# Expert phase of a four-layer transformer kernel on sorted tiles of tokens, with indexed DMAs around it

## The chip, the core and the metric

The kernel runs on one core of a Trainium2 chip. The time is the device time of one execution in microseconds (us). Five engines work side by side, each through its own instruction queue: TensorE (PE) does matrix products and transposes, VectorE (DVE), ScalarE (ACT) and GpSimd (POOL) do elementwise work, and SyncE (SP) issues DMAs. They hand work over through semaphores. Before each matmul stands a load of its stationary operand (PEld), which overlaps the matmul ahead of it.

## What is computed

The input x is 32 sequences of 64 tokens with 256 features, so 2048 tokens. Four layers follow one another: gated cross attention with a feed-forward part, a memory gate, a layer with two experts, and a second gated cross attention with a feed-forward part. The part that the change touches most is the end of the third layer:

```python
vm = vm.at[:, :-1].set((tt[:, :-1] == 1) & (tt[:, 1:] == 1))
...
mi = rms_norm(hidden_states, ln_post_attn_w)
v_out = jax.nn.silu(mi @ v_gate) * (mi @ v_up) @ v_down
l_out = jax.nn.silu(mi @ l_gate) * (mi @ l_up) @ l_down
hidden_states = hidden_states + jnp.where(vm, v_out, l_out)
```

`vm` says for each token which of two experts it belongs to. Gate and up weights are 256x688, down weights 688x256.

## The kernel before

The program runs eight phases one after another: `gated_attention` (0), `feed_forward` (1), `memory_gate` (2), `self_attention` (3), `cross_attention` (4), `experts` (5), `gated_attention` (6) and `feed_forward` (7), with a `setup` ahead of them. `end_phase` puts a barrier of all engines between two phases. All of x stays in SBUF, as 16 tiles of 128 tokens (`core.x`, two more tiles are padding). Every phase walks over 8 blocks of two tiles (256 tokens). Its first and last steps are written out, and the steps between are a hardware loop, on each engine (`sweep`). Within an engine the order of work is the order in which the code stands.

Each fp32 operand of a product is split into a high part of type fp32r and a low part, and `three` (L445 to L447) issues the three matmuls high-high, high-low and low-high. While a phase runs, SP loads the raw weights of the following one into `w_raw`, one chunk a block (L266), and POOL splits the chunk (L277, L279). `keep_clock` (L459) issues matmuls whose result nobody reads.

**Expert phase.** Both experts are computed for all tokens. The normalised rows are multiplied once by `vm` and once by `not_vm` (L337, L338), so that a row is zero for the expert it doesn't belong to. These two copies are joined along the contraction, which is so four chunks of 128 deep (XC = 4) instead of two. For one block TensorE does 8 transposes (L371), then `down` of the block before and `up` of this block. `up` goes over six chunks of the hidden width (116 or 114 wide) and twice (gate, up) over four contraction chunks, so 6 x 2 x 4 x 3 = 144 matmuls with 256 moving columns. `down` is 2 x 6 x 3 = 36 matmuls with 512 moving columns, since both experts' down weights stand side by side. ACT computes silu (L2218), DVE the product (L2230) and the high part (L2233), POOL the low part (L2160). `add_experts` (L1494, L1499) adds the two halves of the result, masked again, to x.

**Neighbours.** In `cross_attention` a step on DVE holds two softmax tiles, and POOL does the next block's norm, the split of the following weights, and the two divisions of the softmax (L506, 1024 columns each). DVE adds the block's result to x (L2085), one step late. In `gated_attention` POOL does, in a step: norm, two copies of the context (L764), the split of weights (L277, L279), the low part of the block after (L402), and two divisions (L506). In the setup DVE makes `vm` and `not_vm` (L671 to L674), the low part of the context (L678), and the low part of three quarters of the first weights (L684); it is the last engine at work there.

## Time and profile before

| what | us |
|---|---|
| median of 3 runs (lowest, highest) | 1287.29 (1285.61, 1288.05) |
| the profiled execution, its own time | 1286.81 |
| its span in the trace | 1285.0 |
| expert phase, from the first DVE instruction to that of the next phase | 219.71 |

The profiled execution took 1.81 us more than its span, and the median is 2.29 us more than the span. The expert phase is taken from the timeline of VectorE (750.63 to 970.34 us). In the rows further down, a line of a timeline gives start, duration, engine, line of the kernel, operation, operands (written first, then read) and, in square brackets, how long the engine had been idle and what released it. A name such as `psum<-p_xh,w_h` means that the operation writes psum and reads the other two.

### The profile page before, as it was taken

Reading aid. Unit: us, or ns where it says so; the run is one execution under the profiler, and the core shown is the slowest. Engines: PE = TensorE matmul, PEld = TensorE weight load, DVE = VectorE, ACT = ScalarE, POOL = GpSimd, SP = SyncE. Lnnn points to the kernel's source line nnn. Section 1 sums busy time; section 2 is a strip of 40 time slices with the busy share of each in tenths; the row PEclk is TensorE's granted clock in tenths of the full one; section 3 lists DMA queues with packets and bytes.
Section 4 is the critical chain, followed back from the end, with each engine's and each line's share of the span. In section 5 each row is a group of like instructions: output and inputs, shape, how many; then the busy total and the mean of one; then the engine's idle time right before and its main releaser. Section 6 shows DMA issues by size and latency. Waiting matters only on the chain. (4 is left out here: it accounts for less than half of the span.)

```text
span 1285.0 us, 34069 instructions
## 1 busy us (share of the span) xinstructions
PE 1187.6 (92%) x13230; PEld 1031.6 (80%) x13230; DVE 775.9 (60%) x1524; ACT 539.4 (42%) x1067; POOL 434.3 (34%) x591
## 2 busy tenths in 40 slices
PE   4999999999897898888788889999998999998998
PEld 4899998899787566665455569999996999997998
DVE  5654554566387668777588944554444556444765
ACT  3655655222343355454466621111114665563322
POOL 3443333111244242433466623333332433431000
PEclk8999999999899999999899999999999999999999
DMA  6121122000000000000111100000000312211000
GB/s 220 44 74 49 41 55 60 9 8 5 25 25 17 4 3 3 2 3 1 35 35 34 34 14 13 14 23 12 12 12 13 80 41 55 67 41 33 18 24 24
DMA packets 47929, 41.14 MB, mean 32 GB/s; under 512 B 3400, under 2 KB 41488, under 8 KB 47760
## 3 DMA queue, kind: packets, MB, share of 16 engines
q1 hardware_dynamic: 47648, 40.52, 11.3%
q8 instruction: 28, 0.46, 0.2%
q14 instruction: 13, 0.11, 0.0%
q10 hardware_dynamic: 240, 0.06, 0.0%
HBM read 21.69 MB, written 2.10 MB: 19 GB/s over the span
## 5 line engine op out<-in xcount | busy, mean ns | idle before, releaser
L445 PE MATMUL psum<-p_xh,w_h 128*128 128x256 f32 (+2 forms) x912 | 258.4, 283 | 5.1 <-DVE p_xl L412 2.2
L447 PE MATMUL psum<-p_xh,w_l 128*128 128x256 f32 (+2 forms) x912 | 255.9, 281 | 0.0
L446 PE MATMUL psum<-p_xl,w_h 128*128 128x256 f32 (+2 forms) x912 | 255.7, 280 | 0.0
L506 POOL TENSOR_TENSOR p_e<-p_e,p_inverse 128x1024 f32<-128x1024 f32 x64 | 122.2, 1909 | 248.5 <-DVE p_inverse L502 248.5
L445 PEld LDWEIGHTS psum<-p_xh,w_h 128*128 128x128 f32 (+2 forms) x912 | 167.8, 184 | 10.1 <-DVE p_xl L412 3.6
L446 PEld LDWEIGHTS psum<-p_xl,w_h 128*128 128x128 f32 (+2 forms) x912 | 167.8, 184 | 0.6
L447 PEld LDWEIGHTS psum<-p_xh,w_l 128*128 128x128 f32 (+2 forms) x912 | 167.9, 184 | 0.0
L486 DVE TENSOR_REDUCE p_top<-psum 128x16 f32<-128x1024 f32 x64 | 77.9, 1217 | 128.7 <-PE psum L852 123.4
L445 PE MATMUL psum<-w_h,p_hid_h 128*128 128x256 f32 (+1 forms) x352 | 111.9, 318 | 0.0
L446 PE MATMUL psum<-w_l,p_hid_h 128*128 128x256 f32 (+1 forms) x352 | 109.8, 312 | 0.0
L447 PE MATMUL psum<-w_h,p_hid_l 128*128 128x256 f32 (+1 forms) x352 | 109.7, 312 | 0.0
L527 ACT ACTIVATE p_pt<-psum 128x512 f32<-128x512 f32 x128 | 70.2, 594 | 78.3 <-PE psum L518 78.3
L445 PE MATMUL psum<-w_h,p_oh 128*128 128x256 f32 (+1 forms) x304 | 94.8, 312 | 0.8 <-DVE p_ol L540 0.8
L1156 ACT ACTIVATE p_hid<-psum 128x512 f32<-128x512 f32 x64 | 38.3, 598 | 126.0 <-PE psum L447 126.0
L2218 ACT ACTIVATE p_silu<-psum 114x256 f32<-114x256 f32 (+1 forms) x48 | 18.4, 384 | 171.4 <-PE psum L447 171.4
L459 PE MATMUL psum<-causal,ident_b 128*128 128x512 bf16 x286 | 79.0, 419 | 12.0 <-PEq L212 12.0
L446 PE MATMUL psum<-w_l,p_oh 128*128 128x256 f32 (+1 forms) x304 | 89.9, 296 | 0.0
L447 PE MATMUL psum<-w_h,p_ol 128*128 128x256 f32 (+1 forms) x304 | 89.8, 296 | 0.0
L491 DVE TENSOR_TENSOR p_e<-psum,p_top 128x1024 f32<-128x1024 f32 x64 | 78.3, 1224 | 8.9 <-DVE p_top L486 2.4
L518 PE MATMUL psum<-cols,p_e 128*128 128x128 f32 x512 | 70.6, 279 | 13.8 <-POOL p_e L506 10.1
L518 PEld LDWEIGHTS psum<-cols,p_e 128*128 128x128 f32 x512 | 55.4, 141 | 33.9 <-DVE x L1499 9.7
L500 DVE TENSOR_REDUCE p_total<-p_e 128x16 f32<-128x1024 f32 x64 | 77.4, 1210 | 7.0 <-ACT p_e L496 6.7
(200 smaller groups left out, 2861.8 us busy)
## 6 DMA issues: line engine op xcount, KB each, us to landing
p_vals<-p_staged SPq DMA_DIRECT2D x64, 256.0 KB, 4.4
w_raw<-in_w SPq DMA_DIRECT2D x24, 256.0 KB, 3.6
w_raw<-in_w SPq DMA_DIRECT2D x8, 536.0 KB, 3.6
w_raw<-in_w SPq DMA_DIRECT2D x8, 384.0 KB, 3.3
raw_w<-in_w SPq DMA_DIRECT2D x4, 512.0 KB, 7.4
out<-x SPq DMA_DIRECT2D x8, 256.0 KB, 2.1
x<-in_x SPq DMA_DIRECT2D x1, 1792.0 KB, 13.6
raw_w<-in_w SPq DMA_DIRECT2D x1, 1024.0 KB, 15.2
```

The lines of the kernel that those rows point to most:

```text
L445: pe.matmul(out, sh, mh, start=start, stop=False)
L446: pe.matmul(out, sh, ml, start=False, stop=False)
L447: return pe.matmul(out, sl, mh, start=False, stop=stop)
L459: pe.matmul(core.psum[:, bank, :], core.ident_b[:, :], wide(core.causal[:, :], 1, 8), start=True, stop=True)
L486: dve.tensor_reduce(self.top[:, k, :], self.scores(k), AX.X, ALU.max).then_inc(self.top_done, 1)
L491: dve.tensor_tensor(self.e[:, k], self.scores(k), wide(self.top[:, k, :], 2, SEQ), ALU.subtract)\
L500: dve.tensor_reduce(self.total[:, k, :], self.e[:, k], AX.X, ALU.add).then_inc(self.total_done, 1)
L506: pool.tensor_tensor(self.e[:, k], self.e[:, k], wide(self.inverse[:, k, :], 2, SEQ), ALU.mult)\
L518: done = pe.transpose(core.psum[:, ring.bank(job), q * P:(q + 1) * P], soft.e[:, k, 2 * pair:2 * pair + 2, :], core.col("ident"))
L527: act.activation(pt[:, k, 4 * i:4 * i + 4, :], core.psum[:, ring.bank(job), :], ACT.Copy)\
L1156: act.activation(hid[:, 2 * i:2 * i + 2, :], psum[:, ring.bank(job), :], ACT.Gelu).then_inc(ring.empty_of(job), 1)
L2218: act.activation(silu[0:size, f % 2, :], psum[0:size, ring_g.bank(job), 0:BLK], ACT.Silu).then_inc(silu_done, 1)
```

## The change

**Sorting, in the setup.** The tokens get a rank each. Tokens of the first expert come first, those of the second start at the next multiple of 128, so that each of `SORTED` = 17 tiles belongs to one expert. The ranks are made by prefix sums: seven small matmuls on TensorE and 13 small operations on DVE. `rank` holds each token's row, `pick` each tile's expert (0 or 1).

**Blanking, in phase 1.** SP writes 17 tiles of zeros to the DRAM array `sorted_in`, behind the first load of weights.

**Scatter, in phase 4.** POOL sends the rows of each finished tile of x to their rank in `sorted_in`, with an indexed DMA per tile (16 in all), two blocks late. POOL's steps are written out now, not looped. The last four are issued after the last division, two of them behind the last sum.

**Expert phase.** SP waits for all 16 scatters, then loads the sorted rows back into `core.x` in four DMAs. Each tile goes only through the weights of its expert. Now the tokens are the stationary operand and the weights the moving one. The weight address holds a register, which TensorE loads from `pick` (`value_load`). `up` is, for a tile, 2 halves x 2 x 2 x 3 = 24 matmuls with 346 or 342 moving columns; the hidden rows are turned by 6 transposes (`turn_hidden`); `down` is 18 matmuls with 256 moving columns. DVE and ACT do silu, product, high and low part for half the hidden width at a time, out of PSUM. The sum is done for a whole tile by one operation. SP stores each tile to `sorted_out`. All engines' steps are written out for 17 tiles.

**Gather, in phase 6.** POOL waits for all 17 stores and brings each block's rows back to the order of the tokens by two indexed DMAs; DVE waits for them ahead of each block's norm. POOL's steps are written out.

```diff
+SORTED = TILES + 1
...
+        self.rank = sb("rank", [P, TILES], I32)
+        self.pick = sb("pick", [P, SORTED], I32)
...
+        self.sorted_in = nc.dram_tensor("sorted_in", (SORTED * P, D), F32).ap()
+        self.sorted_out = nc.dram_tensor("sorted_out", (SORTED * P, D), F32).ap()
...
+            dve.wait_ge(rows_made, 5)
+            dve.tensor_copy(is_v[:, 0:TILES], core.vm[:, 0:TILES]).then_inc(types_set, 1)
+            dve.tensor_copy(is_o[:, 0:TILES], core.not_vm[:, 0:TILES]).then_inc(types_set, 1)
+            dve.tensor_scalar(later[:, :], row[:, :], table("tcol"), None, ALU.is_gt).then_inc(types_set, 1)
+            dve.tensor_scalar(thr[:, :], row[:, 0:SORTED], float(P), None, ALU.mult).then_inc(types_set, 1)
...
+            dve.wait_ge(summed, 1)
+            dve.tensor_copy(totals[:, :, :], core.psum[:, 5, 0:2 * P]).then_inc(total_kept, 1)
+            dve.wait_ge(summed, 2)
+            chained(dve.tensor_copy(count[:, :], core.psum[:, 6, 2 * TILES:2 * TILES + 1]))
+            chained(dve.tensor_scalar(sel[:, :], thr[:, :], count[:, 0:1], None, ALU.is_lt))
+            dve.tensor_scalar(core.pick[:, :], sel[:, :], -1.0, 1.0, ALU.mult, ALU.add).then_inc(ranked, 1)
+            chained(dve.tensor_reduce(base[:, :], sel[:, :], AX.X, ALU.add))
+            chained(dve.tensor_scalar(base_rows[:, :], base[:, :], float(P), None, ALU.mult))
+            chained(dve.tensor_tensor(rank_v[:, :], core.psum[:, 6, 0:TILES], core.vm[:, 0:TILES], ALU.mult))
+            chained(dve.scalar_tensor_tensor(rank_o[:, :], core.psum[:, 6, TILES:2 * TILES], base_rows[:, 0:1], core.not_vm[:, 0:TILES],
+                                             ALU.add, ALU.mult))
+            dve.tensor_tensor(core.rank[:, :], rank_v[:, :], rank_o[:, :], ALU.add).then_inc(ranked, 1)
...
+            def gather(t):
+                if n == 0:
+                    return
+                if t == 0:
+                    pool.wait_ge(core.expert_stored, 16 * SORTED)
+                else:
+                    pool.wait_ge(gathered, 16 * BT * t)
+                for i in range(BT * t, BT * t + BT):
+                    at = core.rank[:, min(i, TILES - 1):min(i, TILES - 1) + 1]
+                    pool.indirect_dma_start(core.x[:, i, :], None, core.sorted_out[:, :],
+                                            bass.IndirectOffsetOnAxis(ap=at, axis=0)).then_inc(gathered, 16)
...
+                gather(0)
                 bring_mask(0)
+                gather(1)
                 norm.invert(pool, 0)
                 bring_context(0)
+                gather(2)
...
+                if isinstance(u, int) and u + 2 <= NB:
+                    gather(u + 2)
...
+            def rows_here(t):
+                if n != 0:
+                    dve.wait_ge(gathered, 16 * BT * (t + 1))
...
+                    for r in range(SORTED):
+                        sp.dma_start(core.sorted_in[r * P:(r + 1) * P, :], core.x[:, TILES, :]).then_inc(blanked, 16)
...
+            def scatter(t):
+                pool.wait_ge(ring2.empty_of("cd"), ring2.drained("cd", t))
+                for i in range(BT * t, BT * t + BT):
+                    pool.indirect_dma_start(core.sorted_in[:, :], bass.IndirectOffsetOnAxis(ap=core.rank[:, i:i + 1], axis=0),
+                                            core.x[:, i, :], None).then_inc(core.scattered, 16)
...
+                if t >= 2:
+                    scatter(t - 2)
...
+            scatter(NB - 2)
+            scatter(NB - 1)
...
+            def store(r):
+                sp.wait_ge(added, r + 1)
+                sp.dma_start(rows_out[:, r, :], core.x[:, r, :]).then_inc(core.expert_stored, 16)
+            sp.wait_ge(core.scattered, 16 * TILES)
+            for (a, b), done in zip(GROUPS, landed):
+                sp.dma_start(core.x[:, a:b, :], rows_in[:, a:b, :]).then_inc(done, 16)
+            following.load(sp, 0)
+            for r in range(SORTED):
+                if r % 2 == 0 and r // 2 + 1 < NB:
+                    following.load(sp, r // 2 + 1)
+                store(r)
...
+            norm.invert(pool, 0)
+            for t in range(1, PAIR_TILES):
+                norm.invert(pool, t)
+                following.split(pool, t - 1, started)
...
+            def up(r, e, h):
+                t, k = r // BT, r % BT
+                if h == 0 and k == 0:
+                    pe.wait_ge(ring_x.empty_of("xt"), ring_x.drained("xt", t))
+                if r:
+                    pe.wait_ge(hid_done[h], r)
+                for i, bank in enumerate((G_BANK[h], U_BANK[h])):
+                    for c in range(DC):
+                        at = bass.ds(e * (2 * DC * MOE_FF) + (c * 2 * MOE_FF + i * MOE_FF + HALF_OFF[h]), HALF_COLS[h])
+                        done = three(pe, psum[:, bank, 0:HALF_COLS[h]], [x[:, t % 2, c, tile(k)] for x in (xh, xl)],
+                                     [w[:, at] for w in gu], c == 0, c == DC - 1)
+                done.then_inc(up_done[h], 1)
+            def turn_hidden(r, h):
+                pe.wait_ge(hid_done[h], r + 1)
+                if r:
+                    pe.wait_ge(low_done[h], r)
+                for j, f in enumerate(chunks(h)):
+                    done = pe.transpose(psum[0:F_SIZES[f], H_BANK[h], tile(j)], hid[:, F_OFF[f]:F_OFF[f] + F_SIZES[f]],
+                                        core.col("ident"))
+                done.then_inc(hid_turned[h], 1)
+            def down(r, e):
+                if r:
+                    pe.wait_ge(added, r)
+                for f, size in enumerate(F_SIZES):
+                    if f % HALF == 0:
+                        pe.wait_ge(low_done[f // HALF], r + 1)
+                    at = bass.ds(e * D + f * 2 * D, D)
+                    done = three(pe, psum[:, D_BANK, 0:D], [g[0:size, r % 2, f, :] for g in (hh, hl)], [w[0:size, at] for w in dn],
+                                 f == 0, f == NF - 1)
+                done.then_inc(down_done, 1)
+            keep_clock(pe, core, 7, 10)
+            picked = [pe.value_load(core.pick[0:1, r:r + 1], min_val=0, max_val=1) for r in range(1)]
+            turned.transpose(pe, 0)
+            keep_clock(pe, core, 7, 4)
+            for r in range(SORTED):
+                up(r, picked[r], 0)
+                if r:
+                    turn_hidden(r - 1, 1)
+                if r % 2 and r // 2 + 1 < PAIR_TILES:
+                    turned.transpose(pe, r // 2 + 1)
+                up(r, picked[r], 1)
+                turn_hidden(r, 0)
+                if r + 1 < SORTED:
+                    picked.append(pe.value_load(core.pick[0:1, r + 1:r + 2], min_val=0, max_val=1))
+                if r:
+                    down(r - 1, picked[r - 1])
+            turn_hidden(SORTED - 1, 1)
+            down(SORTED - 1, picked[SORTED - 1])
...
+            rows_high(0)
+            for r in range(SORTED):
+                gate(r, 0)
+                if r:
+                    keep_high(r - 1, 1)
+                if r % 2 and r // 2 + 1 < PAIR_TILES:
+                    rows_high(r // 2 + 1)
+                gate(r, 1)
+                keep_high(r, 0)
+            keep_high(SORTED - 1, 1)
...
+            def hidden(r, h):
+                at = slice(HALF_OFF[h], HALF_OFF[h] + HALF_COLS[h])
+                dve.wait_ge(silu_done[h], r + 1)
+                if r:
+                    dve.wait_ge(hid_turned[h], r)
+                dve.tensor_tensor(hid[:, at], psum[:, U_BANK[h], 0:HALF_COLS[h]], silu[:, h, 0:HALF_COLS[h]], ALU.mult)\
+                   .then_inc(hid_done[h], 1)
+            def keep_low(r, h):
+                size, part = F_SIZES[h * HALF], slice(h * HALF, (h + 1) * HALF)
+                dve.wait_ge(high_done[h], r + 1)
+                dve.tensor_tensor(hl[0:size, r % 2, part, :], psum[0:size, H_BANK[h], 0:HALF * P].rearrange("p (f t) -> p f t", f=HALF),
+                                  f32(hh[0:size, r % 2, part, :]), ALU.subtract).then_inc(low_done[h], 1)
...
+            def residual(r):
+                dve.wait_ge(down_done, r + 1)
+                dve.tensor_tensor(core.x[:, r, :], psum[:, D_BANK, 0:D], core.x[:, r, :], ALU.add).then_inc(added, 1)
+            rows_here(0)
+            norm.stats(dve, 0)
+            norm.normalise(dve, 0)
+            rows_low(0)
+            for r in range(SORTED):
+                following_pair = r // 2 + 1
+                if r > 1:
+                    residual(r - 2)
+                if r % 2 == 0 and following_pair < PAIR_TILES:
+                    rows_here(following_pair)
+                    norm.stats(dve, following_pair)
+                hidden(r, 0)
+                if r:
+                    keep_low(r - 1, 1)
+                if following_pair < PAIR_TILES:
+                    if r % 2 == 0:
+                        norm.normalise(dve, following_pair)
+                    else:
+                        rows_low(following_pair)
+                hidden(r, 1)
+                keep_low(r, 0)
+            residual(SORTED - 2)
+            keep_low(SORTED - 1, 1)
+            residual(SORTED - 1)
```

How the change moves instructions is shown at three places. First TensorE in the expert phase. Before, a step begins with these rows (`p_xn` are the normalised rows, `p_hid_h` and `p_hid_l` the two parts of the hidden rows):

```order
L371 MATMUL psum<-cols,p_xn 128x128 x8
L453 REGISTER_ALU
L2189 ISA
L445 MATMUL psum<-w_h,p_hid_h 128x512
L446 MATMUL psum<-w_l,p_hid_h 128x512
L447 MATMUL psum<-w_h,p_hid_l 128x512
```

With the change, the middle of a tile's turn reads so (L2300 is `turn_hidden`, L2328 the load of the register, L452 to L454 is `three`):

```order
L454 MATMUL psum<-w_h,p_xl 128x342
L2300 MATMUL psum<-cols,p_hid 116x128 x2
L2300 MATMUL psum<-cols,p_hid 114x128
L2328 TENSOR_LOAD pick
L2328 ISA x2
L452 ISA
L452 MATMUL psum<-w_h,p_hid_h 128x256
L453 REGISTER_ALU
L453 MATMUL psum<-w_l,p_hid_h 128x256
L454 MATMUL psum<-w_h,p_hid_l 128x256
```

The down product has half the columns a row, a register is loaded ahead of it, and register instructions stand between the matmuls of each group of three.

Second, POOL at the end of the cross attention. Before (loop end, then the expert phase):

```order
L505 REGISTER_ALU
L506 TENSOR_TENSOR p_e<-p_e,p_inverse 128x1024
L134 REGISTER_ALU
L134 COMPARE_AND_BRANCH
L1848 UNCONDITIONAL_BRANCH
L211 ISA
L2152 UNCONDITIONAL_BRANCH
L2154 MEMSET spare 128x1
```

With the change:

```order
L286 TENSOR_TENSOR w_l<-w_raw,w_h 128x1072
L1954 DMA sorted_in<-x,rank 2176x256 x2
L513 TENSOR_TENSOR p_e<-p_e,p_inverse 128x1024 x2
L1954 DMA sorted_in<-x,rank 2176x256 x4
L1936 UNCONDITIONAL_BRANCH
L218 ISA
L2271 UNCONDITIONAL_BRANCH
L2273 MEMSET spare 128x1
```

Two DMAs now stand ahead of a block's divisions (L513 is the division), and four ahead of the barrier.

Third, DVE in the setup. Before:

```order
L673 TENSOR_TENSOR vm<-p_typef 128x16
L674 TENSOR_SCALAR not_vm<-vm 128x16
L678 TENSOR_TENSOR ctx_t<-psum,ctx_t 128x512 x4
L680 COPY rope<-psum 128x32
L684 TENSOR_TENSOR w_l<-raw_w_65,w_h 128x1024 x3
```

With the change:

```order
L715 COPY rope<-psum 128x32
L717 COPY p_totals<-psum 128x256
L719 COPY p_count<-psum 128x1
L720 TENSOR_SCALAR p_sel<-p_thr,p_count 128x17
L721 TENSOR_SCALAR pick<-p_sel 128x17
L722 TENSOR_REDUCE p_base<-p_sel 128x1
L723 TENSOR_SCALAR p_base_rows<-p_base 128x1
L724 TENSOR_TENSOR p_rank_v<-psum,vm 128x16
L725 SCALAR_TENSOR_TENSOR p_rank_o<-psum,p_base_rows,not_vm 128x16
L727 TENSOR_TENSOR rank<-p_rank_v,p_rank_o 128x16
L731 TENSOR_TENSOR w_l<-raw_w_65,w_h 128x1024 x3
```

Nine operations stand ahead of the last three; four more stand ahead of the context's low part.

## Rows read from the trace of the kernel before

**Rows 1.** The first line of the page of the kernel before.

```profile
span 1285.0 us, 34069 instructions
```

**Rows 2.** Busy us by stretch, one block: PE, PEld, DVE, ACT, POOL; granted clock, DMA, GB/s.

```profile
803.58:829.84 26.26, 26.26 (x190) 24.62 (x189) 13.00 (x30) 3.87 (x11) 8.75 (x13) 1.00 0.05 15
```

**Rows 3.** Timeline of TensorE in the expert phase: start, duration, line, operation, operands, count.

```profile
758.62 0.38 PE L445 MATMUL psum<-p_xh,w_h 128*116 128x256 f32 x1 [1.02 <-DVE p_xl L412]
...
775.61 0.28 PE L447 MATMUL psum<-p_xh,w_l 128*114 128x256 f32 x1
775.73 1.04 PE L371 MATMUL psum<-cols,p_xn 128*128 128x128 f32 x8
...
776.85 0.39 PE L446 MATMUL psum<-w_l,p_hid_h 116*128 116x512 f32 x1
...
780.58 0.40 PE L447 MATMUL psum<-w_h,p_hid_l 114*128 114x512 f32 x1
```

**Rows 4.** Timeline of VectorE at the two ends of the expert phase.

```profile
749.00 0.69 DVE L2085 TENSOR_TENSOR x<-psum,x 128x512 f32<-128x512 f32 x1 [1.09 <-PE psum L447]
750.63 0.75 DVE L300 BATCH_NORM_STATS2 bn<-x 128x6 f32<-128x256 f32 x2 [0.94 <-PEq L212]
...
753.35 0.41 DVE L337 TENSOR_SCALAR p_xn<-x,rstd,vm 128x256 f32<-128x256 f32 x1 [1.62 <-POOL rstd L321]
...
968.55 0.87 DVE L1499 SCALAR_TENSOR_TENSOR x<-psum,vm,x 128x256 f32<-128x256 f32 x2
970.34 0.75 DVE L300 BATCH_NORM_STATS2 bn<-x 128x6 f32<-128x256 f32 x2 [0.93 <-PEq L212]
```

**Rows 5.** Groups of instructions by line: count, busy time, mean ns of one, idle before.

```profile
L2230 DVE TENSOR_TENSOR p_hid<-psum,p_silu 114x256 f32<-114x256 f32 (+1 forms) x48 | 20.4, 424 | 86.4 <-ACT p_silu L2218 86.4
...
L527 ACT ACTIVATE p_pt<-psum 128x512 f32<-128x512 f32 x128 | 70.2, 594 | 78.3 <-PE psum L518 78.3
...
L2218 ACT ACTIVATE p_silu<-psum 114x256 f32<-114x256 f32 (+1 forms) x48 | 18.4, 384 | 171.4 <-PE psum L447 171.4
```

**Rows 6.** Timeline of GpSimd (POOL) in cross attention, last block but for the end.

```profile
733.27 2.49 POOL L279 TENSOR_TENSOR w_l<-w_raw,w_h 128x1072 f32 x1 [0.17 <-POOL w_h L277]
737.64 1.90 POOL L506 TENSOR_TENSOR p_e<-p_e,p_inverse 128x1024 f32<-128x1024 f32 x1 [1.88 <-DVE p_inverse L502]
742.57 1.90 POOL L506 TENSOR_TENSOR p_e<-p_e,p_inverse 128x1024 f32<-128x1024 f32 x1 [3.03 <-DVE p_inverse L502]
```

**Rows 7.** Timeline of VectorE in cross attention beside POOL's 737.64 row.

```profile
738.41 1.68 DVE L402 TENSOR_TENSOR p_xl<-p_y,p_xh 128x512 fp32r<-128x512 f32 x1
```

**Rows 8.** Timeline of POOL in the gated attention that follows, one block.

```profile
1105.27 1.29 POOL L402 TENSOR_TENSOR p_xl<-p_y,p_xh 128x512 fp32r<-128x512 f32 x1 [6.45 <-ACT p_xh L394]
```

**Rows 9.** Timeline of SyncE's DMA queue; the duration is the issue.

```profile
970.29 0.34 SPq L266 DMA_DIRECT2D w_raw<-in_w  x1
```

**Rows 10.** DMA issues by line: count, KB each, median us to landing.

```profile
p_vals<-p_staged SPq DMA_DIRECT2D x64, 256.0 KB, 4.4
...
out<-x SPq DMA_DIRECT2D x8, 256.0 KB, 2.1
```

**Rows 11.** Timeline of VectorE in the setup.

```profile
8.46 0.22 DVE L666 TENSOR_SCALAR p_posf<-p_posf 64x128 f32<-64x128 f32 x1
8.71 0.28 DVE L667 TENSOR_TENSOR p_posf<-p_posf 64x128 f32<-64x128 f32 x1
...
14.52 4.81 DVE L684 TENSOR_TENSOR w_l<-raw_w,w_h 128x1024 fp32r<-128x1024 f32 x3
```

**Rows 12.** Timeline of TensorE across the end of one loop turn.

```profile
1043.31 0.28 PE L447 MATMUL psum<-w_h,p_ol 128*128 128x256 f32 x1
1043.43 0.28 PE L445 MATMUL psum<-ctx_t,w_h 128*128 x1
```

**Rows 13.** Timeline of TensorE at the start of the first phase.

```profile
20.18 0.55 PE L445 MATMUL psum<-ctx_t,w_h 128*128 128x256 f32 x1 [7.76 <-PEq L212]
```

**Rows 14.** Busy time by stretch at the start of the first phase; PEclk is the granted clock.

```profile
20.00:24.00 4.00, 3.82 (x15) 3.19 (x16) 1.93 (x7) 0.00 (x0) 1.99 (x6) 0.50 0.58 226
```

202 lines of the change are left out of this document (102 added, 100 removed).

## Prediction

> **What bounds the kernel now.** I read the views from the coarse to the fine. The first line of the page gives the span, 1285.0 us [rows 1]. The view by stretch, cut to one block of the expert phase, gives TensorE 26.26 busy of 26.26 us at full granted clock, DVE 13.00, POOL 8.75, ACT 3.87 [rows 2]. So this phase goes by TensorE alone, and what it does in matmuls is what counts. The timeline of TensorE gives the price of one. From 758.62 to 775.61 us lie 143 starts of 256-column matmuls: 0.119 us each. From 776.85 to 780.58 lie 16 of 512 columns: 0.233 each. Eight transposes start at 775.73 and the 512-column rows are at their pace again at 776.85, 1.12 us, of which one 512-column matmul is 0.233: 0.1 each, and 0.1 for the change-over [rows 3]. Check: 144 x 0.119 + 36 x 0.233 + 0.9 = 26.4, and the block takes 26.26. The printed durations (0.28, 0.40) overlap and are not the price. The timeline of DVE gives the ends of the phase: the last sum of the phase before ends at 749.69, the norm starts at 750.63, the last sum here ends at 969.42 and the next norm starts at 970.34 [rows 4]; the first matmul stands at 758.62 [rows 3]. So the body, first matmul to last sum, is 210.8 us.
>
> **The body.** Between 256 and 512 columns a column costs (0.233 - 0.119) / 256 = 0.00045 us, so one of 344 takes 0.158 (by the pace of 512 columns alone, 0.157). A tile has 24 of these (3.79), 18 of 256 columns (2.14), 6 + 2 transposes (0.8; 36 of the rows in all, two a tile) and two change-overs to matmuls (0.1 each): 6.9 us. The kernel before took 13.1 us for 128 tokens, so the cut is nearly a half, but there are 17 tiles, not 16. 17 x 6.9 = 117.5. At the end low and high part of the last half tile lie open, some 1.0, and the sum 0.4: 119.0. **The body loses 91.8 us.**
>
> That holds if the others keep up. DVE in a tile: two products of 344 columns, two low parts of 384, a sum of 256, and half a pair's norm. A 256-column product takes 424 ns [rows 5]; scaled up, 0.55 + 0.55 + 0.6 + 0.6 + 0.42 + 1.4 = 4.1 us. ACT: 256 columns of silu 384 ns, 512 of a copy 594 [rows 5], so 4 x 0.5 + 0.5 = 2.5. POOL has the norm and a split in two tiles. All under 6.9. The hand-offs: the first half's product is ready some 1.3 us after its last matmul (0.5 silu, 0.55 product, the rest hand-offs), and TensorE has 2.2 us of other work ahead of the turn; high and low part of a half take 1.3, with the same cover ahead of `down`.
>
> **The register.** `value_load` is in no row. It stands behind the transposes in TensorE's queue, so what it costs is what the queue ahead doesn't hide. The nearest rows for nothing: at the end of a loop turn TensorE's queue has register, compare and branch instructions, and the next matmul starts at 1043.43, 0.12 behind the one at 1043.31, the usual pace [rows 12]. The register instructions among the matmuls are such too. The nearest row for a trip to memory is the shortest landing shown, 2.1 us for a store of 256 KB [rows 10]; the three transposes ahead hide 0.3, so 1.8 are open at the most. I take 0.3 for each of 16, **+4.8** (0 to +29), near the lower end since the trip is one word. The Trainium skill (Runtime: NRT & Kernel Launch, Instruction fetch mechanics) gives about 200 ns for loading one register from HBM; by that the term would be 3.2 at most, and no row here shows it.
>
> **The start of the phase.** POOL must issue two scatters behind the last sum (749.69). The issue of an indexed DMA on POOL, d, is in no row. Lower bound: SP's issue of a plain one, 0.34 [rows 9]; upper: the longest steady POOL operation, 1.9 [rows 6]. I take d = 1.2, in the middle. Then: 2.4 for two issues, 2.2 to landing (a 256 KB store takes 2.1, the value placement 4.4 [rows 10]), 2.8 for the load back with its hand-offs. DVE's norm starts at 757.1 instead of 750.6, +6.5. The way to the first matmul was 8.0 us (750.63 to 758.62). Now it has half the normalised rows, transposes and no separate high part: 2.7 to the normalising [rows 4], then 0.8, 0.6, 0.9, 0.9 and 0.4 of hand-offs, 6.3: -1.7. **+4.8.**
>
> **The end.** Last store 2.2, two issues 2.4, landing 2.2 are 6.8, and the barrier lies beside it; before, 0.92 [rows 4]. **+5.8.** POOL then issues two more gathers ahead of the first norm's inverse, 2.4 beside 1.2 us of statistics: **+1.2.**
>
> **The clock.** At the start of the first phase, after TensorE had idled 7.76 us [rows 13], the granted clock was 0.50 for 4 us [rows 14], the lower level (1.2 GHz). Both new gaps are some 5 us. Four us of half-speed work lose 2. Part of that work there only keeps the clock or stands ahead of a wait: **+2** (0 to +4).
>
> **The setup.** DVE works there without a pause up to its end, so every operation added counts. A small one starts 0.25 behind the one ahead [rows 11]. Thirteen are 3.2, and one round to TensorE and back for the totals is 1.5: **+4.7** (3 to 7). It stands ahead of the 14.52 row.
>
> **What costs nothing.** The zeros for `sorted_in` are 17 DMAs in a phase whose blocks have over 20 us and one weight load. The gathers of phase 6 are 2d = 2.4 a block on POOL and stand in its wait of 6.45 us for ACT [rows 8]. The scatters stand in its wait of 1.88 ahead of the first division [rows 6], so this slips by 0.5. DVE's low part takes 1.68 beside that division [rows 7] against 0.69 for a sum of as many columns [rows 4]: it waits for POOL, and DVE bounds that phase. So a slip may cost 0.5 in each of 6 blocks, or, where the division falls behind, free up to 1.0: 0, bounds -6 and +5. The second division has 3.03 us of wait before it.
>
> **Sum.** -91.8 + 4.8 + 4.8 + 5.8 + 1.2 + 2 + 4.7 = -68.5. Span 1216.5; with 2.29 between span and median, 1218.8: **1219 us.**
>
> **Rivals.** *The register load stalls TensorE* nearly in full: 1.8 us x 16 = 29 instead of 4.8, so 1243. For it: nothing shows that the queue looks past such a load. Against: rows 12. 0.13.
>
> *The tile's chain becomes the bound.* A tile is half a block, so each hand-off must be done in half the time. If ACT and DVE come late by 1.7 us a tile, it takes 8.6: +29, 1248. For it: DVE's 2-port work is held by POOL (1.68), and POOL splits weights here too. Against: 4.1 of 6.9 busy. 0.12.
>
> *Slower than before: issuing on POOL.* With d unknown, the boundaries cost 6d (7.2 are in the sum), the two DMAs between the last division (ends 744.5) and the last sum (749.7) 2d - 5.2, each of 6 blocks in phase 4 costs 2d - 4.9, and each of 6 in phase 6 costs 2d - 6.45, where positive. That is 32d - 73 for large d. It eats the gain at d = 4.7 us: above that the kernel is slower than before, 1300 at 5.1. For it: 128 rows a DMA, and DVE, which shares something with POOL [rows 6, 7], is busy nearly throughout phase 4. Against: no row on POOL is near that. The Trainium skill (SBUF — State Buffer, SBUF: two separate sides) says that descriptors of a DMA issued by GpSimd can't be written while DVE runs a 2-port operation, and that an issue of some 0.6 us then takes 3.1. By that estimate d = 3.1 in phase 4 alone and the sum would be some 8 us higher, still a gain. 0.06 for d above 4.7.
>
> *Less than priced:* no stall at the register, short issues, no clock loss: 1200 to 1206. 0.09. That the change skips less than it says is excluded: 17 tiles are fixed in the code whatever the tokens are.
>
> The forecast's own case has 0.60. **Range 1204 to 1248:** it holds the forecast's case, the register rival and most of the chain's. A measurement tells some 0.2% (2.6 us) from no change. Faster by over 0.2%: 0.93; within: 0.01; slower: 0.06.
>
> **What would show it.** TensorE's 346-column rows start 0.158 apart. One tile takes 6.9 to 7.2, the body 119 to 125. Idle time of TensorE ahead of the down matmuls is the register; ahead of L2300, the chain. POOL's queue shows d directly. The norm of phase 5 starts some 7.5 us behind the last sum, that of phase 6 6.8. The setup ends 4.7 later. Wrong is the forecast if TensorE isn't over 0.95 busy in the body, if d is above 2.5, or if the blocks of phase 4 or 6 get longer.

## The result and the profile after

| what | us |
|---|---|
| before, median of 4 runs (lowest, highest) | 1286.45 (1279.40, 1288.05) |
| changed, median of 4 runs (lowest, highest) | 1216.60 (1214.77, 1217.09) |
| ratio, with its 95% interval | 0.9458 (0.9439 to 0.9477) |
| span of the profiled execution, before and changed | 1285.0 and 1212.9 |

The forecast was 1219 us with a range of 1204 to 1248. The span fell by 72.1 us where the sum said 68.5. The terms agree less well than the total: the largest misses are 7 us (the body) and 2 to 3 us (phases 4 and 7, set at nothing), and they lie in both directions.

Time is compared by stretch. The marks are the first statistics of each phase's norm on VectorE, the first up matmul and the last sum.

| stretch | before | changed | difference | forecast |
|---|---|---|---|---|
| setup, to the first statistics | 20.18 | 24.37 | +4.19 | +4.7 |
| phases 0 to 3 (1 and its seam to 2: -0.81) | 596.46 | 595.25 | -1.21 | 0 |
| phase 4, statistics to last sum | 133.05 | 135.87 | +2.82 | 0 |
| last sum to first up matmul | 8.93 | 14.94 | +6.01 | +4.8 |
| body of phase 5, register loads included | 210.80 | 116.75 | -94.05 | -87.0 |
| last sum of phase 5 to statistics of phase 6 | 0.92 | 6.83 | +5.91 | +5.8 |
| phase 6 | 211.90 | 214.17 | +2.27 | +1.2 |
| phase 7 | 102.76 | 104.72 | +1.96 | 0 |
| loss of clock at the two ends | | in the rows above | | +2 |

**The body.** Timeline of TensorE, one tile: start, duration, line, operation, operands, count. L2300 is the turn of the hidden rows; ahead of it stands `up`, behind it `down`.

```profile
785.50 0.32 PE L453 MATMUL psum<-w_l,p_xh 128*128 x1
785.66 0.32 PE L454 MATMUL psum<-w_h,p_xl 128*128 x1
785.81 0.49 PE L2300 MATMUL psum<-cols,p_hid 128*116 128x128 f32 x3
786.06 0.36 PE L452 MATMUL psum<-w_h,p_hid_h 116*128 x1
786.26 0.28 PE L453 MATMUL psum<-w_l,p_hid_h 116*128 x1
786.38 0.28 PE L454 MATMUL psum<-w_h,p_hid_l 116*128 x1
```

Up matmuls start 0.16 apart and down matmuls 0.12, as worked out from [rows 3]. Three transposes with the change-over take 0.25. The turn of the first half stands at 785.81 in this tile and at 881.10 fourteen tiles later, so a tile takes 6.81 us (6.9 forecast). The view by stretch of the body answers to [rows 2]. Its columns are the busy us of PE, PEld, DVE, ACT and POOL, the granted clock, the DMA share and GB/s:

```profile
770.43:887.18 116.75, 116.00 (x848) 114.86 (x848) 73.35 (x157) 35.03 (x85) 31.16 (x48) 1.00 0.15 43
```

TensorE is busy in 0.99 of it. There is no idle time ahead of L2300 (the chain) or ahead of `down` (the register).

**The two ends.** Timeline of VectorE and of POOL, where [rows 4] had 0.94 and 0.92 us:

```profile
754.80 0.69 DVE L2186 TENSOR_TENSOR x<-psum,x 128x512 f32<-128x512 f32 x1 [1.09 <-PE psum L454]
764.42 0.75 DVE L307 BATCH_NORM_STATS2 bn<-x 128x6 f32<-128x256 f32 x2 [8.93 <-DMA x<-sorted_in]
...
886.76 0.42 DVE L2401 TENSOR_TENSOR x<-psum,x 128x256 f32<-128x256 f32 x1 [1.59 <-PE psum L454]
894.01 0.75 DVE L307 BATCH_NORM_STATS2 bn<-x 128x6 f32<-128x256 f32 x2 [6.83 <-DMA x<-sorted_out,rank]
```

```profile
755.77 0.95 POOL L1954 DMA_INDIRECT sorted_in<-x,rank  x1 [4.06 <-DVE x L2186]
757.03 0.96 POOL L1954 DMA_INDIRECT sorted_in<-x,rank  x1 [0.30 <-issue]
761.48 0.10 POOL L2273 MEMSET spare<- 128x1 f32 x1 [3.49 <-POOLq L219]
...
894.25 0.96 POOL L824 DMA_INDIRECT x<-sorted_out,rank  x1 [2.31 <-DMA x<-sorted_out,rank]
895.51 0.95 POOL L824 DMA_INDIRECT x<-sorted_out,rank  x1 [0.30 <-issue]
896.48 0.21 POOL L320 TENSOR_TENSOR ve<-mv,cols 128x2 f32<-128x2 f32 x1
```

An indexed DMA costs POOL 0.96 us and 0.30 to the next, so d is 1.26 (1.2 forecast). Behind the second scatter POOL sits 3.49 us in the barrier. What it does there stands in two more views: its queue's instructions of line L1936, with which phase 4 ends, and the landings of the tile `sorted_in` for these two scatters:

```profile
L1936 POOLq DRAIN  x1: 4610/4610/4610, 755.5 to 755.5; - x1
DMA to landing us min/median/max: 2.4/2.4/2.4
```

The DRAIN runs in POOL's queue from 755.54 to 760.15, so it ends 2.16 us behind the second scatter's issue (757.99) and 0.7 behind its landing (757.03 + 2.4 = 759.4). The other 1.33 us, to 761.48, are the barrier of all engines that follows. In phase 6 the two gathers of block 1 hold the inverse of block 0's norm, whose first operation comes at 896.48.

**Phase 4.** One block of POOL and the VectorE row beside it, which answer to [rows 6] and [rows 7]:

```profile
724.92 1.07 POOL L1954 DMA_INDIRECT sorted_in<-x,rank  x1 [0.17 <-issue]
726.30 0.97 POOL L1954 DMA_INDIRECT sorted_in<-x,rank  x1 [0.30 <-issue]
727.29 1.91 POOL L513 TENSOR_TENSOR p_e<-p_e,p_inverse 128x1024 f32<-128x1024 f32 x1
```

```profile
727.49 2.27 DVE L409 TENSOR_TENSOR p_xl<-p_y,p_xh 128x512 fp32r<-128x512 f32 x1
```

The first division starts at 727.29, 0.65 us behind its inverse, and VectorE's low part takes 2.27 us where [rows 7] had 1.68. From the fourth block on the blocks are 15.15 to 15.30 us long. Before, three of these five were 14.54 or 14.55, and the two right behind a stretch of lower clock 15.36 and 15.38.

**The setup.** VectorE, where [rows 11] had the three low parts of the weights at 14.52:

```profile
15.69 0.42 DVE L717 COPY p_totals<-psum 128x256 f32<-128x256 f32 x1
18.49 0.16 DVE L719 COPY p_count<-psum 128x1 f32<-128x1 f32 x1 [2.38 <-PE psum L661]
...
20.00 3.49 DVE L731 TENSOR_TENSOR w_l<-raw_w,w_h 128x1024 fp32r<-128x1024 f32 x3
```

VectorE waits 2.38 us for TensorE's prefix sums. Its low parts take 1.32 less than before: POOL's own low part ran beside them then (to 15.97) and is over by 20.00 now.

**A seam to leave out.** The end of phase 1 and the start of phase 2 took 34.88 us in the changed kernel and 38.91 in a variant whose code is the same there. The lines of both (changed kernel, then `scatter_between`) differ in the granted clock, 1.00 and 0.87:

```profile
324.00:358.88 34.88, 29.07 (x251) 27.40 (x250) 15.45 (x35) 11.64 (x22) 10.03 (x18) 1.00 0.09 24
```

```profile
322.58:361.49 38.91, 33.21 (x251) 31.31 (x250) 15.49 (x36) 11.85 (x22) 10.15 (x18) 0.87 0.08 21
```

So a difference of less than 4 us between two spans of single executions says little. Below, stretches are compared, not spans, wherever the question is a few us.

### The profile page after: what moved, and what is told of

It is laid out like the page before. It is cut to its first block and busy times, and to the rows that moved or that the text cites. A ratio compares the mean times of both kernels' runs of the same rounds, so it can differ in the third digit from the quotient of the medians.

```text
span 1212.9 us, 32719 instructions
## 1 busy us (share of the span) xinstructions
PE 1096.6 (90%) x12588; PEld 952.4 (79%) x12588; DVE 752.6 (62%) x1462; ACT 544.5 (45%) x1073; POOL 432.3 (36%) x582
## 5 line engine op out<-in xcount | busy, mean ns | idle before, releaser
L513 POOL TENSOR_TENSOR p_e<-p_e,p_inverse 128x1024 f32<-128x1024 f32 x64 | 122.2, 1911 | 233.2 <-DVE p_inverse L509 233.1
L452 PE MATMUL psum<-p_xh,w_h 128*128 128x256 f32 x528 | 151.2, 286 | 4.5 <-ACT p_keys L1018 1.7
L454 PE MATMUL psum<-p_xh,w_l 128*128 128x256 f32 x528 | 149.2, 282 | 0.0
L453 PE MATMUL psum<-p_xl,w_h 128*128 128x256 f32 x528 | 149.0, 282 | 0.0
L452 PEld LDWEIGHTS psum<-p_xh,w_h 128*128 128x128 f32 x528 | 100.9, 191 | 9.3 <-DVE p_xl L419 2.1
L452 PE MATMUL psum<-w_h,p_hid_h 128*128 128x256 f32 (+1 forms) x358 | 103.6, 289 | 0.3 <-DVE x L2401 0.3
L453 PEld LDWEIGHTS psum<-p_xl,w_h 128*128 128x128 f32 x528 | 100.9, 191 | 0.1
L454 PEld LDWEIGHTS psum<-p_xh,w_l 128*128 128x128 f32 x528 | 100.9, 191 | 0.0
L453 PE MATMUL psum<-w_l,p_hid_h 128*128 128x256 f32 (+1 forms) x358 | 100.9, 282 | 0.0
L454 PE MATMUL psum<-w_h,p_hid_l 128*128 128x256 f32 (+1 forms) x358 | 100.9, 282 | 0.0
L452 PE MATMUL psum<-w_h,p_oh 128*128 128x256 f32 (+1 forms) x304 | 94.8, 312 | 0.8 <-DVE p_ol L547 0.8
L452 PE MATMUL psum<-w_h,p_xh 128*128 (+2 forms) x264 | 91.3, 346 | 4.0 <-DVE p_by_sin L1855 1.2
L454 PE MATMUL psum<-w_h,p_ol 128*128 128x256 f32 (+1 forms) x304 | 89.7, 295 | 0.0
L453 PE MATMUL psum<-w_l,p_xh 128*128 (+2 forms) x264 | 86.8, 329 | 0.0
L454 PE MATMUL psum<-w_h,p_xl 128*128 (+2 forms) x264 | 86.7, 328 | 0.0
```

The costliest lines, as they stand in the source:

```text
L452: pe.matmul(out, sh, mh, start=start, stop=False)
L453: pe.matmul(out, sh, ml, start=False, stop=False)
L454: return pe.matmul(out, sl, mh, start=False, stop=stop)
L513: pool.tensor_tensor(self.e[:, k], self.e[:, k], wide(self.inverse[:, k, :], 2, SEQ), ALU.mult)\
```

## Experiments

### Does the register load cost anything?

The expert of a tile made a constant:

```diff
-            picked = [pe.value_load(core.pick[0:1, r:r + 1], min_val=0, max_val=1) for r in range(1)]
+            picked = [0 if r < 8 else 1 for r in range(SORTED)]
...
-                    picked.append(pe.value_load(core.pick[0:1, r + 1:r + 2], min_val=0, max_val=1))
```

> The expert of a tile is a constant of the program (tiles 0 to 7 the first expert, the others the second), so there is no register load and all weight addresses are fixed; what is left out is the choice by the data. Theory (the load is hidden: it runs 0.9 us ahead of the transposes behind it): the body of phase 5, 116.75 us from first matmul to last sum, stays within 0.3 us. Rival (the prediction's term of 0.3 us x 16): the body is 4.8 us shorter.

Measured: the body 117.33 us, 0.6 more than with the loads (its granted clock was 0.99 instead of 1.00), and one run of 1215.25 us. The forecast's 4.8 us for the register are not there. The other side, each load done eight times:

```diff
-                    picked.append(pe.value_load(core.pick[0:1, r + 1:r + 2], min_val=0, max_val=1))
+                    for _ in range(8):
+                        e = pe.value_load(core.pick[0:1, r + 1:r + 2], min_val=0, max_val=1)
+                    picked.append(e)
```

> Each tile's register is loaded eight times over instead of once. One load is 0.30 us and a register operation of 0.15 behind it; TensorE's sequencer stands some 0.7 us ahead of its engine when the first is done (785.35 against the first matmul that needs it at 786.06). Theory (hidden by that lead and by nothing else): 7 further loads x 0.45 = 3.15 us less 0.7 us of lead = 2.45 us of idle TensorE ahead of the down product, x 16 = +39 us (+22 if a load costs 0.30 alone). Rival (loads run freely beside matmuls, however many): body unchanged.

Measured: the body 221.95 us, +105. TensorE's timeline in one tile, and the view of the load's line (L2329 here) for that tile:

```profile
798.26 0.49 PE L2300 MATMUL psum<-cols,p_hid 128*116 128x128 f32 x3
802.73 0.58 PE L452 MATMUL psum<-w_h,p_hid_h 116*128 x1 [3.98 <-issue]
803.10 0.41 PE L453 MATMUL psum<-w_l,p_hid_h 116*128 x1
803.32 0.41 PE L454 MATMUL psum<-w_h,p_hid_l 116*128 x1
```

```profile
L2329 PEldq TENSOR_LOAD <-pick x8: 294/296/301, 797.3 to 801.9; - x8
L2329 PEldq FUSED_REGOPS  x8: 146/146/151, 797.7 to 802.2; - x8
L2329 PEldq SEQ_ASSERT  x8: 18/18/18, 797.9 to 802.4; - x8
```

Eight loads run from 797.3 to 802.4, in a row, 0.657 us each (the first and the eighth start 4.6 apart): 0.30 for the load, 0.15 and 0.02 for what follows, the rest between. They start a good microsecond before the engine is through with what stands ahead. 8 x 0.657 = 5.26 less the 3.98 of idle time is an estimate of the lead, 1.28 us. By it one load is covered, and two would be just about (not run). The theory of a lead was right, but both of its numbers were too small, and so was its +39 us. Nor was idle time all: down matmuls start 0.21 apart here, not 0.12, and the granted clock from 802.73 to 806.00 was 0.50, the lower level (1.2 GHz). This tile took 13.6 us instead of 6.8, of which 4.0 are the pause and 2.8 slower work.

### How much slack has the tile's chain?

```diff
+                for k in range(4 if h == 0 else 0):
+                    act.activation(silu[:, h, 0:HALF_COLS[h]], psum[:, G_BANK[h], 0:HALF_COLS[h]], ACT.Silu).then_inc(again, 1)
+                    act.wait_ge(again, 4 * r + k + 1)
```

> ScalarE repeats the silu of each tile's first half four times more, each waiting for the one before: the chain from an up product to its transposes is 4 x (0.46 + some 0.1 to 0.2 of waiting) = 2.2 to 2.6 us longer, 17 times. In the changed kernel the first half's product ends 1.46 us ahead of the transposes that need it (818.61 against 820.07). Theory (1.46 us of slack, then one for one): TensorE waits 0.8 to 1.1 us a tile, the body grows by 13 to 20 us. Rival (the chain goes round with less slack than that, as the prediction's rival of a bounding chain had it): growth near 17 x 2.4 = 41 us. Second rival (slack of more than 2.6 us): no change.

Measured: the body 142.36 us, +25.6, 1.51 a tile, more than the theory's 13 to 20 and less than the rival's 41. TensorE, and the view of the load's line there:

```profile
806.10 0.32 PE L454 MATMUL psum<-w_h,p_xl 128*128 x1
807.28 0.55 PE L2301 MATMUL psum<-cols,p_hid 128*116 128x128 f32 x3 [0.86 <-DVE p_hid L2381]
808.15 0.38 PE L452 MATMUL psum<-w_h,p_hid_h 116*128 x1 [0.32 <-issue]
```

```profile
L2329 PEldq TENSOR_LOAD <-pick x1: 301/301/301, 807.3 to 807.3; - x1
```

The chain is 1.97 us longer (from the end of the half's matmuls to the product's start, 2.66 instead of 0.69). TensorE then shows 0.86 us of idle time in a tile like this and 0.41 where four transposes of x stand in between. Printed durations overlap, so the starts say more: the transposes come at 807.28 and not at 806.26, one matmul's pace behind the last, 1.02 later. So the slack was 0.95 us in such a tile and about 1.4 in the other, as the changed kernel's trace has it (from the product's end to the transposes, 1.00 at 785.81 and 1.46 at 792.84). But the growth is more than the wait: the down matmuls stand 0.87 behind the transposes where they stood 0.25 behind in the changed kernel, 0.62 more, about one load. The load starts at 807.3, together with the transposes, whereas in the changed kernel it starts at 784.9, 0.9 ahead of them. Where TensorE waits, its sequencer has no lead, and the load comes into view. 1.02 and 0.62 are 1.64 for this tile; two tiles in a row take 2.9 more. Both parts of the theory hold, and the size was too low for want of the second.

### What do the scatters cost in phase 4?

```diff
-                if t >= 2:
-                    scatter(t - 2)
                 soft.divide(pool, t, 0)
+                if t >= 2:
+                    scatter(t - 2)
                 soft.divide(pool, t, 1)
```

> GpSimd's pair of scatters stands between the two divisions of a cross-attention block instead of ahead of both. Theory (a shared port): in the changed kernel the first division (L513, 1.91 us) starts 9.73 us into a block instead of 9.12, so all of it runs beside VectorE's L409, which takes 2.06 to 2.27 us instead of 1.68; the blocks are 15.15 to 15.30 us where the kernel before had 14.54 or 15.36. With the pair moved, GpSimd is free when the inverse is ready, L409 is back at 1.68, blocks alternate 14.5 and 15.4 as before, and phase 4 (first statistics to last sum, 135.87 us) is 1.2 to 3.6 us shorter. Rival (the longer blocks are TensorE's clock or a wait on TensorE, and the scatters are innocent): blocks stay at 15.1 to 15.2 and L409 alone may shrink; total within 0.1%.

Measured: 1213.72 us (1212.52 to 1214.55), ratio to the kernel before 0.9435 (0.9419 to 0.9451). This interval and the changed kernel's overlap, so the gain is read from the phase. Phase 4 to its last sum takes 132.83 us instead of 135.87. The gain is 2.2 to 3.2: three further kernels of this document with the same code in phase 4 as the changed kernel take 134.98 to 135.00 there (a fourth 136.47), and the four with the pair moved or taken out 132.65 to 132.83. The changed kernel's 0.9 more lies behind its last block, where the granted clock from 745 to 755 us was 0.83. POOL and VectorE in the block that stands above:

```profile
727.67 1.90 POOL L513 TENSOR_TENSOR p_e<-p_e,p_inverse 128x1024 f32<-128x1024 f32 x1 [1.96 <-DVE p_inverse L509]
729.74 1.33 POOL L1954 DMA_INDIRECT sorted_in<-x,rank  x1 [0.17 <-issue]
731.38 0.96 POOL L1954 DMA_INDIRECT sorted_in<-x,rank  x1 [0.31 <-issue]
732.61 1.90 POOL L513 TENSOR_TENSOR p_e<-p_e,p_inverse 128x1024 f32<-128x1024 f32 x1 [0.26 <-DVE p_inverse L509]
```

```profile
728.44 1.68 DVE L409 TENSOR_TENSOR p_xl<-p_y,p_xh 128x512 fp32r<-128x512 f32 x1
```

POOL waits for the inverse again and the low part is back at 1.68. The same operation takes 0.63 us in a block where no division runs (636.27 in the changed kernel). So the two engines hold each other up, and the scatters cost by the place in which they put the division, not by their own time. All three pairs of rows fit one reading: the low part stands still until the division ends and then takes its 0.6 us. The division ends at 729.20 in the changed kernel, the low part at 729.76. Here they end at 729.57 and 730.12, and before at 739.54 and 740.09 [rows 6, 7]. That is what the Trainium skill (SBUF — State Buffer, SBUF: two separate sides) says of a port pair that VectorE, in an operation with two SBUF inputs, and GpSimd can only have one at a time; the trace agrees, with 0.55 or 0.56 us between the two ends each time.

All scatters in a row at the end:

```diff
-                if t >= 2:
-                    scatter(t - 2)
...
-            scatter(NB - 2)
-            scatter(NB - 1)
+            for t in range(NB):
+                scatter(t)
```

> All 16 scatters are issued in a row, 14 of them behind the last division (749.4 us in the trace), the last 2 behind the last sum. Theory (1.27 us of GpSimd each, 0.96 of issue and 0.30 between two, whatever runs beside them): the last scatter ends at 749.4 + 14 x 1.27 + 2 x 1.27 = 769.7 instead of 757.99 us, phase 5 starts 11.8 us later, the blocks of phase 4 win back 1.2 to 3.6 us: total +8 to +11 us against the changed kernel. Rival (an indexed DMA on GpSimd is held by VectorE's work, as the rival of the prediction had it): without VectorE beside them the 14 take well under 1.27 us each. Second rival (the scatters in the blocks cost nothing): total +11.8.

Measured: 1223.3 us in one run. Phase 4 to its last sum is 132.65 us, and the statistics of phase 5 come 21.51 us behind it instead of 8.93. Sixteen scatters start 1.27 us apart (the first two 1.54) and take 0.96 us each but for the first (1.23). VectorE works beside only two of them; the others run with it idle and are no shorter. Theory and numbers hold (+8.5 in span), and the rival, that without VectorE a scatter takes well under 1.27, is refuted. VectorE is not without effect, though: in `scatter_between` the first scatter of each block is issued 0.38 us ahead of the end of VectorE's low part (729.74 and 730.12 above) and ends 0.95 us behind that end (1.10 in the first block), as if it had waited for it. It takes 1.33 us, against 1.07 in the changed kernel's place. The page of the Trainium skill that the prediction cited (SBUF — State Buffer, SBUF: two separate sides) gives 3.1 us for a DMA of GpSimd beside a VectorE copy, a figure that the prediction took for the issue; the longest of all scatters in these traces took 1.46. No copy from SBUF to SBUF ran beside a scatter, so the page's own case isn't tested here.

### What do the trip through memory and its two ends cost?

No scatters, loads, stores or gathers (their calls and waits are taken out):

> The changed kernel without its trip through memory: no scatters, no loads of sorted rows, no stores and no gathers; phase 5 takes the tiles as they lie. What is left out is the sorting of the rows (the choice of weights per tile stays). Theory (the trip costs what the trace shows at its two ends and in the blocks): last sum to first up matmul 14.94 falls to some 6.9, last sum of phase 5 to statistics 6.83 falls to 0.92, the inverse of phase 6's first norm no longer waits (1.3), phase 4's blocks give 3.0: 18.2 us less than the changed kernel's 1212.9. Rival (the pauses cost more than their length, since the clock falls in them): phase 6's head gives 1 us or more on top, 19.5 or more in all.

Measured: 1197.39 us in one run. Last sum to first up matmul 7.32 us, last sum of phase 5 to statistics 0.92, phase 4 to its last sum 132.77, phase 6 211.49. The differences to the changed kernel are 7.62, 5.91, 3.10 and 2.68, together 19.3, between the theory's 18.2 and the rival's 19.5. Of phase 6's 2.68 the inverse explains 1.3. The other 1.4 goes with the clock: the first blocks of phase 6 in this kernel ran at 1.00, while in the changed kernel the stretch from 896 to 902 us has 0.50. The gathers of the later blocks have no part in it, since `best` below has them and takes the same 211.49 in phase 6. So the rival got its microsecond in phase 6.

Plain copies by SP in place of the scatters:

```diff
+            def copy(t):
+                sp.wait_ge(ring2.empty_of("cd"), ring2.drained("cd", t))
+                for i in range(BT * t, BT * t + BT):
+                    sp.dma_start(core.sorted_in[i * P:(i + 1) * P, :], core.x[:, i, :]).then_inc(core.scattered, 16)
```

> The 16 scatters of phase 4 become plain copies at fixed places, issued by SyncE; what is left out is the sorting on the way in (the gathers stay). Theory 1 (GpSimd's 1.27 us a DMA is the price of an indexed one): phase 4's blocks lose the 3.0 us that moving the scatters won too; behind the last sum two issues of 0.33 and a landing of 1.7 stand in place of 2.2 and 2.2, so first statistics come 8.93 - 1.9 - 0.5 = 6.5 us after the last sum. Theory 2 (besides, the barrier at the phase's end waits for GpSimd's own DMAs to finish: GpSimd sat idle 3.49 us in it): the barrier comes some 0.9 us after the last sum, and statistics 0.65 + 1.7 + 2.9 = 5.3 us after it. Total -5.5 to -7 us against the changed kernel.

```profile
754.58 0.80 SPq L1942 DMA_DIRECT2D sorted_in<-x  x2
756.42 0.10 POOL L2280 MEMSET spare<- 128x1 f32 x1 [7.07 <-POOLq L219]
756.78 2.03 SPq L2271 DMA_DIRECT2D x<-sorted_in  x4
...
759.54 0.75 DVE L307 BATCH_NORM_STATS2 bn<-x 128x6 f32<-128x256 f32 x2 [4.98 <-DMA x<-sorted_in]
```

Measured: statistics 4.98 us behind the last sum, near the 5.3 of theory 2 and not at the 6.5 of theory 1; one run of 1210.82 us. The barrier opens 1.04 us behind SP's last issue, whereas behind POOL's last indexed DMA it took 3.49. That is longer than what the forecast had there, a landing of 2.2. POOL's DRAIN ends here at 749.4 with its last division (747.44 to 749.34), while in the changed kernel it outlasts the landing of the last scatter by 0.7 us. So theory 2 holds, and the trace shows the wait itself.

### Why is phase 7, whose code is the same, longer?

An unused tile in the kernel before, where the change puts its two (64 and 68 bytes a partition):

```diff
         self.rope = sb("rope", [P, 32])
+        self.unused = sb("unused", [P, 33])
```

> The kernel before with one unused tile of 132 bytes a partition where the change puts its rank and pick tiles (64 and 68 bytes), so that every working tile and the weights of the even phases stand as far up as in the changed kernel; nothing else differs. Theory (where the tiles lie sets the pace of fp32 matmuls): the blocks of the two feed-forward phases take 11.95 us as in the changed kernel, not 11.75, those of gated attention 24.57, not 24.68; phase 7 is 104.7 instead of 102.76, phase 1 some 1.4 longer, phases 0 and 6 0.7 shorter each, total +1 to +2.5 us. Rival (something else of the changed kernel, its code or what runs beside it): all phases within 0.3 us of before, as far as the clock allows.

Measured: 1288.12 us (1286.50 to 1289.82, 10 runs) against 1285.41, ratio 1.0029 (1.0017 to 1.0041). One block of phase 7 in the kernel before, in this one and in the changed kernel:

```profile
1219.98:1231.73 11.75, 11.75 (x102) 11.75 (x102) 7.87 (x20) 3.31 (x6) 0.89 (x2) 1.00 0.07 22
```

```profile
1208.32:1220.26 11.94, 11.94 (x103) 11.94 (x102) 7.87 (x19) 3.31 (x6) 0.89 (x2) 1.00 0.07 22
```

```profile
1134.87:1146.81 11.94, 11.94 (x103) 11.94 (x102) 7.87 (x19) 3.31 (x6) 0.89 (x2) 1.00 0.06 22
```

TensorE is busy throughout at the full clock, and the same matmuls take 1.6% longer for 132 unused bytes a partition. Phase 7 takes 104.67 us, as the theory had it. Phases 0 and 6 hardly moved (-0.02, -0.5), against it, and the body of phase 5 got 1.4 us shorter. The way back, in the changed kernel:

```diff
-        at = [self.low_end[n]]
+        at = [-(-self.low_end[n] // 512) * 512 if n in (1, 7) else self.low_end[n]]
```

> The changed kernel with the working tiles of phases 1 and 7 (not their weights) placed from the next multiple of 512 bytes; in the kernel before they began at one by chance, in the changed kernel and in pad_before 192 bytes beyond. Theory (fp32 matmuls go 1.7% slower where the feed-forward tiles lie off such a boundary): blocks of phases 1 and 7 fall from 11.95 to 11.75 us, phase 7 from 104.7 to 102.8, phase 1 by 1.4 net of its seam to phase 2; total -3.3 us. Rival (it is the weights' or the even phases' addresses that count, or where x and ctx stand): blocks stay at 11.95.

Measured: 1210.76 us (1210.40 to 1211.80), ratio 0.9424 (0.9402 to 0.9445); phase 7 is back at 102.78 us. By medians this is 5.8 us less than the changed kernel, but the span fell by 4.3, and 2.3 of that lie in phase 0, whose code and tiles are the same; what counts as shown is the blocks. All ten kernels with the tiles 192 bytes off (so counted by the expectation) have 11.94 to 11.96 in every full block of both phases; none of the four others has one above 11.76. That is a cause shown, for this one offset; others weren't tried, so where the limit lies isn't known. It isn't the whole pace, though: kernels on the boundary have blocks of 11.34 too, most often the first, and one (the last below) has six in a row in phase 7, with the same addresses as another that stays at 11.75. What chooses between those two paces is open.

### A version that uses this

`best` has five edits (its expectation lists them), `best_aligned` the alignment besides.

> Five edits to the changed kernel: scatters between the two divisions; the seven rank operations behind the three halves of the weights in the setup; gather of block 1 on a semaphore of its own, so that it is issued right behind that of block 0 and not ahead of the norm's inverse; the loads of the sorted rows issued by SyncE at the end of phase 4, as the scatters land, not behind the barrier; 16 more clock-keeping matmuls in phase 6's head and 4 more in phase 5's. Expected against the changed kernel by the traces: phase 4 -3.0; setup -1.6 to -2.4 (TensorE's chain of 2.3 us and VectorE's split run side by side); inverse -1.3; loads -1.3 (barrier 3.49 us behind the last scatter, landing some 2.2); clock -0.5 to -2. Sum -8 to -10: 1207.5 us. Rival (the pause at phase 5 is ruled by the barrier and not by the loads, and more matmuls at half clock stand in the way of the transposes): -5 to -6.

> The five edits and the alignment of phases 1 and 7 together. If each stands for itself: best less 3.3 us, some 1204 us. Rival (the alignment is no cause): as best.

Measured: `best` 1209.71 us (1208.27 to 1210.06), 0.9414 (0.9392 to 0.9435); `best_aligned` 1204.82 us (1203.05 to 1206.22), 0.9374 (0.9355 to 0.9394). Against the changed kernel's median `best` gains 6.9 us, less than the 8 to 10 expected. By stretches against the changed kernel, `best` has: setup -1.9, phase 6 -2.7 (gather and clock), phase 4 to its last sum only -1.7, and last sum to first up matmul +0.15. In phase 4 the last four blocks are back at 14.58 (one 15.35); two earlier ones are longer than in `scatter_between` (16.07 and 15.29 instead of 15.11 and 14.54), and why is open. The way to the first up matmul is where the rival was right:

```profile
759.59 5.20 PE L468 MATMUL psum<-causal,ident_b 128*128 128x512 bf16 x14 [8.26 <-PEq L221]
764.63 0.60 PE L380 MATMUL psum<-cols,p_xn 128*128 128x128 f32 x4
```

The statistics come 7.53 us behind the last sum, 1.4 earlier. They start with the barrier (POOL's row behind it stands at 759.55) and no longer wait for rows. But 14 matmuls at half clock stand in TensorE's queue until 764.6, behind a norm that was ready at 762.95. Seven instead of 14:

> best_aligned with 7 clock-keeping matmuls instead of 14 ahead of phase 5's first transposes. In best_aligned the 14 took 5.2 us from the barrier's release, and the transposes of the first rows came at 762.87, 1.6 us behind the norm they could have followed; first up matmul 15.08 us after the last sum. Theory (the 14 stand in the way): the transposes follow the norm at once, at half clock (some 1.1 instead of 0.60 us), the first up matmul comes some 0.9 us earlier, 14.2 after the last sum, and the body is no longer than 117.0. Rival (what the shorter wait gives, the half clock takes: transposes, the 4 matmuls behind them and the first up matmuls all slower): 15.0 or more. Total within 0.1% of best_aligned in both.

```profile
758.04 3.14 PE L468 MATMUL psum<-causal,ident_b 128*128 128x512 bf16 x7 [8.26 <-PEq L221]
761.46 0.98 PE L380 MATMUL psum<-cols,p_xn 128*128 128x128 f32 x4 [0.28 <-DVE p_xn L343]
```

Measured: 1202.67 us (1201.92 to 1207.21), ratio 0.9361 (0.9344 to 0.9378). The first up matmul comes 13.87 us behind the last sum instead of 15.08, the body is 116.76. The intervals of this and of `best_aligned` overlap; the gain of 1.2 us is read from the trace. The profiled executions differ by more, 3.2 us, but that is the faster pace of phase 7 (99.99 us instead of 103.17), which is not explained. By its median it is the fastest version here, about 14 us (1.1%) under the changed kernel's.

## Why the prediction was right, term by term

**Body (-91.8).** Right in kind and 2.3 us too cautious: a tile is 6.81 us, not 6.9, which over 17 tiles is 1.5 (17 x 6.9 is 117.3, where the prediction has 117.5). Its 116.75 us lie below the 119 to 125 that the prediction gave for the body. Reading the price of a matmul from the spacing of starts held for the new width too.

**Register (+4.8).** Wrong: 0. The step that failed is the price of the load net of cover. The load is 0.66 us, of which the three transposes were credited with 0.3. The lead of TensorE's sequencer, some 1.28 us, was not counted. By that estimate the range's upper end, 29, and its rival would have needed a load of 3.1 us.

**Start (+4.8).** +6.0. The two issues (2.49 us from the last sum to the second one's end, 2.4 put) and the load (2.9, 2.8 put) were right. Between them the working had a landing of 2.2 and nothing behind it. The second scatter landed 1.5 us behind the end of its issue, and then POOL's queue took 0.7 and the barrier 1.33 more, 3.49 in all. The way from the statistics to the first matmul took 6.0 (6.3 put).

**End (+5.8) and inverse (+1.2).** +5.9 and +1.3.

**Clock (+2).** Of about the right size as far as it is known: 1.4 in phase 6, by `in_place`. At the start it is part of the +6.0 and wasn't measured apart.

**Setup (+4.7).** +4.2, of which 0.7 is a later landing of the tables (8.92 against 8.20). TensorE's round was longer than put, 2.8 from the copy of the totals to the next operation, and the weights' low parts were 1.3 shorter.

**Scatters in the blocks (0, between -6 and +5).** +2.8 here; by the runs with the pair moved or taken out, 2.2 to 3.2. The working had named the mechanism, a slip of the division by 0.5 beside VectorE's low part, and then took the middle of a gain and a loss. The rows of before held more: the low part ended 0.55 us behind the division and started 0.77 behind its start [rows 6, 7]. With a slip of 0.5, and with the 0.6 measured, the division still starts first, so the low part only ends later; the gain would have needed a larger slip. Six blocks at 0.5 are 3.0. Moving the pair takes them away. The prediction named longer blocks in phase 4 as a sign that it is wrong, and for this term the sign came true.

**Not in the sum at all:** the addresses. +2.0 in phase 7 and 1.2 in six blocks of phase 1, from two tiles of 132 bytes. This and the two terms above (+2.8, +1.2) are what the two cautious ones (-2.3, -4.8) were set off against. So the kind of the change and its main term, the body, were foreseen, but that the total came within 4 us is in part luck: 4.8 us for a register that costs nothing stood in for costs that the sum didn't have.

**Rivals.** The register didn't stall, and the chain has 1.0 to 1.4 us of slack a tile. Neither is far off, by estimates from these runs: two more loads a tile (three are 1.97 us against a lead of 1.28) or 1.5 us more on the way would make TensorE wait, and a wait brings the load into view; the lower clock came with pauses of some 4 us, hardly with those of 0.4 to 0.9 (granted 0.99). The slower case is refuted: the second of two indexed DMAs starts 1.26 to 1.77 us behind the first, far from 4.7.

## What to carry to other kernels

A register load on an engine's queue was free here up to the sequencer's lead, and it came into view where the engine waited for something else; so price it together with the waits. Put work on an idle engine where it doesn't move that engine's next operation onto one that shares with it. When SBUF tiles are added ahead of others, keep the large ones at the byte boundaries they had, and look at phases whose code didn't change.
